# Attention's row sums of exponentials: additions on GpSimd spread anew over the chunks, and a few on VectorE

**Profiler page.** One profiled execution on the slowest core, in us unless ns is written; L12 is line 12 of the kernel. 1 busy time (PEld: TensorE's weight loads), 2 busy tenths in 40 slices (PEclk: granted clock), 3 DMA queues, 4 the chain that ended last, 5 costly groups with the idle time before them and its releaser, 6 DMA issues. The chain is left out here.

```text
span 3605.3 us, 63262 instructions
## 1 busy us (share of the span) xinstructions
PE 3473.9 (96%) x26058; PEld 2447.6 (68%) x26058; DVE 1977.7 (55%) x3577; ACT 1468.0 (41%) x1839; POOL 1560.5 (43%) x672
## 2 busy tenths in 40 slices
PE   8999998999999999999999999999969999999999
PEld 7888885565565565565565556556537888888887
DVE  3221117766666666666666666666615666642223
ACT  3111112555555555555555555555542222221111
POOL 0000001867877877786786787778530000000000
PEclk9999997999999999999999999999989999999999
DMA  6343325021111111112111111110026787755553
GB/s 210 114 130 112 116 86 118 23 51 48 35 40 48 47 27 50 47 31 53 48 32 43 49 37 37 48 40 9 10 88 206 228 226 225 213 196 171 178 182 127
DMA packets 248224, 340.69 MB, mean 94 GB/s; under 512 B 55440, under 2 KB 150288, under 8 KB 247952
## 3 DMA queue, kind: packets, MB, share of 16 engines
q1 hardware_dynamic: 247952, 336.87, 31.8%
HBM read 203.08 MB, written 133.17 MB: 93 GB/s over the span
## 5 line engine op out<-in xcount | busy, mean ns | idle before, releaser
L683 DVE TENSOR_REDUCE p_part_max<-p_qm 128x1 f32<-128x512 f32 (+3 forms) x2240 | 1407.8, 671 | 642.1 <-PE p_qm L533 386.6
L503 POOL TENSOR_TENSOR p_psums<-p_psums,p_probs 128x1024 f32<-128x1024 f32 x560 | 1331.8, 2378 | 82.0 <-ACT p_probs L646 2.1
L646 ACT ACTIVATE p_probs<-p_km 128x1024 f32<-128x1024 f32 x896 | 879.3, 1022 | 480.5 <-PE p_km L561 444.4
L533 PE MATMUL p_qm<-p_k_st,p_q_st 96*128 96x512 f32 (+3 forms) x2560 | 913.8, 421 | 12.3 <-DMA p_q_st<-q_hi 10.7
L533 PEld LDWEIGHTS p_qm<-p_k_st,p_q_st 96*128 96x128 f32 x2560 | 481.0, 194 | 250.7 <-issue 109.4
L561 PE MATMUL p_km<-p_q_st,p_k_st 97*128 97x512 f32 x1792 | 598.9, 416 | 14.6 <-ACT p_probs L646 9.6
L568 PE MATMUL p_o<-p_probs,p_v 128*32 128x256 f32 (+1 forms) x9216 | 581.7, 371 | 0.0
L499 POOL TENSOR_TENSOR p_psums<-p_probs 128x1024 f32<-128x1024 f32 x95 | 226.6, 2386 | 476.5 <-ACT p_probs L646 476.5
L568 PEld LDWEIGHTS p_o<-p_probs,p_v 128*32 128x32 f32 x9216 | 270.7, 110 | 216.8 <-issue 45.3
L561 PEld LDWEIGHTS p_km<-p_q_st,p_k_st 97*128 97x128 f32 x1792 | 311.8, 191 | 114.2 <-ACT p_probs L646 75.8
L41 PE MATMUL p_acc<-p_xT_hi,p_w_hi 128*128 128x512 f32 x640 | 250.4, 391 | 9.5 <-DVE p_w_lo L226 9.5
(11 more groups left out here) (150 smaller groups left out, 4127.7 us busy)
## 6 DMA issues: line engine op xcount, KB each, us to landing
p_q_st<-q_hi SPq DMA_DIRECT2D x128, 256.0 KB, 4.8
p_x_raw<-in_xT SPq DMA_DIRECT2D x64, 256.0 KB, 3.5
q_hi<-p_out_hi SPq DMA_DIRECT2D x64, 256.0 KB, 2.0
q_lo<-p_out_lo SPq DMA_DIRECT2D x64, 256.0 KB, 2.3
p_q_st<-q_lo SPq DMA_DIRECT2D x64, 256.0 KB, 4.4
attended_T<-p_o_raw SPq DMA_DIRECT2D x128, 128.0 KB
p_a_raw<-attended_T SPq DMA_DIRECT2D x32, 512.0 KB, 5.3
p_recip<-reciprocals SPq DMA_DIRECT2D x128, 128.0 KB, 6.8
```

What stands on the lines that cost most here:

```text
L503: pool.tensor_tensor(sums[:, :, :], sums[:, :, :], probs[s % PB][:, :, :], ALU.add).then_inc(added, 1)
L533: last = pe.matmul(bank[:, x * keys:(x + 1) * keys], q_st[par][0:ROWS, c, h + x, sub * P:(sub + 1) * P], k_st[par][0:ROWS, j * CK:j * CK + ...
L646: act.activation(tile[:, :, :].rearrange("p h q -> p (h q)"), km[s % 2][:, :, :].rearrange("p a b -> p (a b)"), ACT.Exp, scale=SCALE).then ...
L683: dve.reduce_max(part_max[c][:, h:h + heads, sub, j], qm[bank_of(i)][:, 0:item_width(i)].rearrange("p (h k) -> p h k", h=heads), AX.X).the ...
```

**Timings so far.**

| | before |
|---|---|
| time, median of 3 runs | 3604.06 us (3602.28 to 3615.19) |
| time of the profiled execution | 3607.39 us |
| its span | 3605.3 us |
| TensorE busy (PE) | 3473.9 us, 96% |
| VectorE busy (DVE) | 1977.7 us, 55% |
| ScalarE busy (ACT) | 1468.0 us, 41% |
| GpSimd busy (POOL) | 1560.5 us, 43% |
| granted TensorE clock, mean | 0.988 |

**Reference program.**

```python
q = (x @ wq).reshape(b, s, NH, HD)          # NH = 32, HD = 32
k = (x @ wk).reshape(b, s, NKV, HD)         # NKV = 8, repeated 4 times
v = (x @ wv).reshape(b, s, NKV, HD)
scores = jnp.einsum('bihd,bjhd->bhij', q, k) * SCALE
scores = jnp.where(causal, scores, jnp.finfo(scores.dtype).min)
attn = jax.nn.softmax(scores, axis=-1)
out = jnp.einsum('bhij,bjhd->bihd', attn, v)
...
x = _layernorm(x + out @ wo)
x = _layernorm(x + ffn(x))
```

**Change tried.** Which tiles GpSimd adds is set anew for each chunk. Before, it was the first 2c-1 tiles of chunks 2 to 7 (3, 5, 7, 9, 11, 13); now it is 3, 5, 6, 7, 9, 10, 10 tiles of chunks 1 to 7. In chunks 4 to 7 VectorE adds the last three tiles into `vsums`, in two additions (one of the full width, one of the half), which stand in its program behind the reductions of the slot; one set of `ones` matmuls takes that sum in. What neither adds still goes through `ones` matmuls tile by tile. In the last group GpSimd's tiles stay as they were, and VectorE adds all the others from chunk 1 on. ScalarE waits for VectorE's additions before it writes over a `probs` buffer.

```diff
-        def __init__(self, pooled):
-            self.pooled = pooled
-            self.adds_before = [sum(max(0, m - 1) for m in pooled[:c]) for c in range(NC + 1)]
-            self.chunks = [sum(m > 0 for m in pooled[:c]) for c in range(NC + 1)]
+        def __init__(self, pooled, first):
+            self.pooled, self.first = pooled, first
+            adds = [max(0, m - 1) for m in pooled]
+            own = [max(0, 2 * c + 1 - m) for c, m in enumerate(first)]
+            self.adds_before = [sum(adds[:c]) for c in range(NC + 1)]
+            self.own_before = [sum(own[:c]) for c in range(NC + 1)]
+            self.chunks = [sum(a + b > 0 for a, b in zip(pooled[:c], own[:c])) for c in range(NC + 1)]
...
+        def on_vector(self, s):
+            c, t = STEPS[s]
+            return t >= self.first[c]
...
-    SUMS = Sums([2 * c - 1 if c > 1 else 0 for c in range(NC)])
-    LAST_SUMS = Sums([c + 1 if c > 2 else 0 for c in range(NC)])
-    NADD, NCHUNK = SUMS.adds_before[NC], SUMS.chunks[NC]
+    POOLED = [0, 3, 5, 6, 7, 9, 10, 10]
+    SUMS = Sums(POOLED, [2 * c - 1 if c > 3 else 2 * c + 2 for c in range(NC)])
+    LAST_POOLED = [c + 1 if c > 2 else 0 for c in range(NC)]
+    LAST_SUMS = Sums(LAST_POOLED, [m if c > 0 else 2 * c + 2 for c, m in enumerate(LAST_POOLED)])
+    NADD, NOWN, NCHUNK = SUMS.adds_before[NC], SUMS.own_before[NC], SUMS.chunks[NC]
...
+        vsums = [sb(f"p2_vsums{i}", [P, REP, CQ], F32) for i in range(2)]
...
                 for s in steps:
                     t = STEPS[s][1]
                     last = weighted(v[par][:, t, :], probs[s % PB], 0, offset(s), t == 0)
-                    if not plan.on_pool(s):
+                    if not plan.on_pool(s) and not plan.on_vector(s):
                         last = weighted(ones[:, :], probs[s % PB], CQ, offset(s), False)
                 last.then_inc(slot_done, 1)
                 if t == 2 * c + 1 and plan.pooled[c]:
                     pe.wait_ge(added, n * NADD + plan.adds_before[c + 1])
-                    weighted(ones[:, :], psums[c % 2], CQ, 0, False).then_inc(chunk_done, 1)
+                    last = weighted(ones[:, :], psums[c % 2], CQ, 0, False)
+                if t == 2 * c + 1 and plan.own_before[c + 1] > plan.own_before[c]:
+                    pe.wait_ge(own_added, n * NOWN + plan.own_before[c + 1])
+                    last = weighted(ones[:, :], vsums[c % 2], CQ, 0, False)
+                if t == 2 * c + 1 and plan.summed(c):
+                    last.then_inc(chunk_done, 1)
...
+                if plan.on_vector(u % NS):
+                    at_least(act, own_added, (n if u >= 0 else n - 1) * NOWN + plan.own_through(u % NS))
...
-            def group(n, placed):
-                for items in placed:
-                    for ahead, i in items:
-                        item(n + ahead, i)
+            def add(n, s, plan):
+
+                c, t = STEPS[s]
+                sums, o = vsums[c % 2], offset(s)
+                dve.wait_ge(exp_done, n * NS + s + 1)
+                if t == plan.first[c] + 1:
+                    at_least(dve, chunk_done, n * NCHUNK + max(0, plan.chunks[c] - 1))
+                    dve.tensor_tensor(sums[:, :, :], probs[(s - 1) % PB][:, :, :], probs[s % PB][:, :, :],
+                                      ALU.add).then_inc(own_added, 1)
+                else:
+                    dve.wait_ge(own_added, n * NOWN + plan.own_through(s) - 1)
+                    dve.tensor_tensor(sums[:, :, o:CQ], sums[:, :, o:CQ], probs[s % PB][:, :, o:CQ],
+                                      ALU.add).then_inc(own_added, 1)
+
+            def group(n, placed, plan=SUMS):
+                for c, steps in SLOTS:
+                    for s in steps:
+                        for ahead, i in placed[s]:
+                            item(n + ahead, i)
+                    for s in steps:
+                        if STEPS[s][1] > plan.first[c]:
+                            add(n, s, plan)
```

More of the change, by code:

```diff
@@ L276, in adds_through, with own_through, summed @@
             return self.adds_before[c] + max(1, t)
-    SUMS = Sums([2 * c - 1 if c > 1 else 0 for c in range(NC)])
-    LAST_SUMS = Sums([c + 1 if c > 2 else 0 for c in range(NC)])
-    NADD, NCHUNK = SUMS.adds_before[NC], SUMS.chunks[NC]
+        def own_through(self, s):
+            c, t = STEPS[s]
+            return self.own_before[c] + max(1, t - self.first[c])
+        def summed(self, c):
+            return self.chunks[c + 1] > self.chunks[c]
+    POOLED = [0, 3, 5, 6, 7, 9, 10, 10]
[3 more added lines that the diff above has]
+    NADD, NOWN, NCHUNK = SUMS.adds_before[NC], SUMS.own_before[NC], SUMS.chunks[NC]
     TLAG = 4
@@ L374, in attend @@
         added = sem("p2_added")
+        own_added = sem("p2_own_added")
         chunk_done = sem("p2_chunk_done")
@@ L616, in output @@
             def output(n, c, plan):
-                if plan.pooled[c]:
+                if plan.summed(c):
                     act.wait_ge(chunk_done, n * NCHUNK + plan.chunks[c + 1])
@@ L700, in _ @@
                 group(n, STEADY)
-            group(NG - 1, CLOSING)
+            group(NG - 1, CLOSING, LAST_SUMS)
 class Chain:
```

**After the run.** New time over old: 1.011, so slower.

The changed kernel took 3646.63 us (median of 4 runs, 3638.97 to 3657.4) against 3606.88 us before (median of 4 runs, 3602.28 to 3615.19): 1.011 times as long, with a 95% interval of 1.0077 to 1.0143. The forecast was 3534 us. Its profiled execution took 3648.23 us with a span of 3646.2 us.

A forecast was written before the change was run, and what follows sets the result against it. TensorE was taken to bound attention: 45 us of matmuls in 15 groups, some 12 in the last and 40 of waits made 97 us, less about 27 given back to VectorE's additions, giving 3534 us, range 3500 to 3582.

The forecast's parts named there:

- VectorE's two additions at 1.22 and about 0.7 us: Between the reductions that free the qm banks: four additions of each length a group, 7.7 us in all.
- TensorE bounds attention, so matmuls taken away shorten the end: Attention: removed matmuls shorten the end almost one for one; 3.0 us a group, 45 us over 15 groups.
- TensorE's waits for GpSimd's sums, 58.7 us in 29 waits, mostly go and give 40 us: At a chunk's end: GpSimd has 9 additions instead of 12 in the last chunk, so most waits go, 40 us.
- VectorE has idle time enough for eight additions a group, 7.7 us in all, and only about 27 us are given back: While TensorE is at the values: VectorE mostly idles there, so its additions give back about 27 us of the gain.
- A stop of TensorE costs its own length: Attention, unstated: the slower case lets all 7.7 us of additions show in 15 groups, 115 us, with no clock loss.
- The last group saves some 12 us of matmuls: Last group: ones sets go from about 39 full and 8 half to 13 full and 1 half, some 12 us.
- The strongest way to the other side: Attention: additions awaiting the slot's last exponential delay reductions, TensorE stops; 115 us against 97, about 3622 us; slower 0.06.

**Why the prediction was wrong.**

**The main cause.** The forecast was 3534 us and the kernel took 3646.63 us, because VectorE's additions stand still while GpSimd adds. With VectorE's additions replaced by one-input operations of the same length at the same places the kernel took 3535.45 us; with VectorE's additions kept and GpSimd's cut to 64 elements it took 3535.77 us. So the price of the collision is about 111 us, more than the some 71 us that the kernel gains without it. The forecast priced VectorE's two additions at 1.22 and about 0.7 us, from rows of the feed-forward part, where GpSimd does nothing. In attention GpSimd is busy 79% of the time (1105.58 of 1400 us), and there they took 1.445 and 1.708 us on average and up to 1.8 and 2.69 us in the groups between the first and the last. That wait, and what it set off in TensorE, turned a gain into a loss. The Trainium skill says this in SBUF — State Buffer, Who interferes with whom: a VectorE instruction with two SBUF inputs contends with a GpSimd instruction that reads SBUF, the ports that they share are an exclusive lock, so that the one that comes second is blocked until the other is through, and a `tensor_reduce` does not contend on this chip. The runs agree on each count: half-width additions took 2.68 us beside GpSimd's and 0.69 us without them; an addition of GpSimd that began during one of VectorE's took 3.17 us instead of 2.38; and maxima over the same tiles took 1210 and 688 ns beside GpSimd.

**Step by step.**

- *TensorE bounds attention, so matmuls taken away shorten the end.* Right for the steady groups (the 14 between the first and the last; "a group" below is one of them, measured between the copies of two groups' last outputs). The kernel with GpSimd's new spread alone took 127.21 us a group. The one with VectorE's one-input operations has 4 full and 4 half sets of `ones` matmuls fewer (2.6 us at 0.43 and 0.215 us a set) and took 124.71 us.
- *TensorE's waits for GpSimd's sums, 58.7 us in 29 waits, mostly go and give 40 us.* Right in kind, mis-sized. That row of the kernel before sums the idle time of weight loads and of matmuls, and so counts a wait twice, once at the weight load and once at the matmul behind it; the matmuls alone waited 27.3 us, once in each of 14 groups of the kernel before:

```profile
PE p_o L568 <- POOL p_psums L503: 27.3, 14, 2.0
```

With GpSimd's work spread anew and no additions on VectorE a group went from 129.77 to 127.21 us; 0.43 us of that is one set of matmuls, which leaves 2.1 us a group, some 30 us in 14 groups. That kernel took 3568.67 us, 0.9886 of before.

- *VectorE has idle time enough for eight additions a group, 7.7 us in all, and only about 27 us are given back.* This is the step that failed. The load was not the matter: one-input operations put the same load in the same places, and no matmul waited for VectorE's maxima (`part_max`) between 1000 and 2400 us. What failed was the length of one addition, and what a delay costs. TensorE has three banks (`qm`) for the scores that VectorE reduces; at the end of one chunk it ran on for about 1.3 us after the half-width addition had begun, and then stood 2.07 us. In the changed kernel these waits come to 47.5 us in 1400 us (24.8 + 22.7), 4.5 us a group.
- *A stop of TensorE costs its own length.* The forecast assumed this silently. On average it costs about twice that here: after most of these stops the granted clock falls from 1.00 to 0.50 (1.2 GHz) while work is plenty. From 1000 to 2400 us the mean clock was 0.97 instead of 1.00, that is about 4.0 us of full-speed work a group (3.3 to 4.6 us, as 0.97 is rounded). Waits and clock, 4.5 and 4.0 us, together account for the 7.6 us by which a group exceeds the 124.71 us without collisions; of the 0.9 us by which they overshoot, the rounding can explain most. With a mere delay of VectorE by 1.9 us at two places a group, without a collision, the same pair appeared: waits of up to 1.4 us, a clock of 0.97, and 3631.05 us instead of 3535.45. There a group with the two stops took 127.93 us where the clock stayed at 1.00 and 132.66 us where it fell.
- *The last group saves some 12 us of matmuls.* Wrong as well. It took 122.9 us before, 128.9 us after, 126.4 us with one-input operations in place of VectorE's additions and 124.7 us with GpSimd's cut short: no gain even without collisions. With its own program as before the change, behind groups with the new spread alone, it took 124.3 us, so 1.4 us of such a difference need no cause in its program. The last group of the kernel before (first), of the kernel with one-input operations (second):

```profile
2546.90:2669.80 122.90, 114.26 (x1187) 65.18 (x1187) 42.43 (x68) 70.38 (x80) 59.44 (x25) 0.99 0.03 10
```

```profile
2472.30:2598.60 126.30, 110.88 (x923) 60.62 (x922) 77.69 (x101) 71.11 (x80) 59.30 (x25) 0.91 0.03 10
```

TensorE's clock, third from the right, is 0.99 in the first and 0.91 in the second. A fifth of the matmuls is gone (923 instead of 1187), but the ones left ran in part at the lower level. That the sparser matmuls caused the lower clock is what the rows suggest; no run separates it from the other changes in that group.

- *The strongest way to the other side* named VectorE's additions holding up the reductions until TensorE runs out of banks, at about 3622 us. That was the right chain, with the wrong reason for the delay (the wait for a slot's last exponential instead of GpSimd) and without the clock, and it was given far too little chance: 0.06 for any slower outcome.
- *The time without collisions.* It came out at 3535 us, next to the forecast of 3534, and that is luck. The 27 us set aside for VectorE's load were not lost in that way. In their place the waits gave some 30 us instead of 40, and the last group lost 2 to 3.5 us instead of gaining 12.

**What separates the parts.** VectorE's additions with GpSimd's old spread took 3711.96 us, the new spread alone 3568.67 us, and both together 3646.63 us (the kernel before took 3613.29 us beside the first two, 3606.88 beside the third). The new spread helps twice: it removes TensorE's waits for the sums, and GpSimd is done earlier in the last chunk, where VectorE's additions then took 1.22 and 0.69 us (in the groups from 1439 to 1654 us).

**What to carry to other kernels.**

Before an addition is moved from TensorE or GpSimd to VectorE, ask what GpSimd does at that moment: a price read from a stage where it is silent holds only there, and an idle share of VectorE doesn't help if one instruction can take four times its length. Where TensorE is fed through few buffers, price a delay of the feeding engine by how far TensorE runs ahead of it, and add what the clock may take after the stop (here 4.7 us in a group of the delayed kernel). Before a row of waits is priced, see whether it counts the weight load and the matmul behind it as two. When a change has two parts, the one that only redistributes existing work may be the one that gains, as here (3568.67 us by itself).

**What was not expected of the hardware.**

- VectorE's half-width addition took 2.68 us beside GpSimd's additions and 0.69 us without them, four times as long, while GpSimd's own mean rose only from 2378 to 2426 ns. In the last group, full-width additions of VectorE took up to 3.2 us. When VectorE issued two additions in a row, GpSimd's next one went in between, so that the second, shorter addition waited longer (means of 1708 against 1445 ns).
- TensorE's clock fell to 0.50 after single stops of 1.4 to 2.1 us, with TensorE fully busy in front of them and behind. The length of the stop alone does not decide. The kernel before had stops of up to 2.0 us as well, for GpSimd's sums, and its clock stayed at 1.00 from 1000 to 2400 us; with VectorE's additions beside GpSimd's old spread, stops of 2.9 us left it at 1.00; and with VectorE merely delayed, the same two stops of 1.4 us lowered it in some groups and not in others. What tells them apart was not tried.
